# Attention scores as four 64-row products per head, two heads of a pair in the two row halves of TensorE

### What is the reference?

```python
h, d = 64, 8                       # 64 features per head, 8 heads, B = 4, S = 1024, F = 512
q, k, v = (to_heads(x @ W + b) for W, b in ((Wq, bq), (Wk, bk), (Wv, bv)))   # x: layer norm of the input
scores = jnp.einsum('bdsh,bdth->bdst', q, k) / SCALE
weights = jax.nn.softmax(scores, axis=-1)
feats = jnp.einsum('bdst,bdth->bdsh', weights, v)
x = x + feats @ Wo + bo
```

### What does the change do?

q and k are each kept once, with the two heads of a pair in rows 0 to 63 and 64 to 127, as a high plane and a low plane. One copy on VectorE and one subtraction on GpSimd, each over 128 rows, replace two or four of each over 64 rows. The scores of both heads of a pair are issued together at every even unit: per half of the keys four products of 64 rows for each head (high and low of q with high and low of k), the two heads in turn, into the two score buffers. The wait ahead of them is for the exponentials of all earlier units, where it was for all but the last one.

```diff
-            def low_parts(use, count, ops_before):
+            def low_part(use, count):
...
-                parts = q_parts[s] if n < 2 else k_high[s]
-                low = q_parts[s] if n < 2 else k_low[s]
-                for h in range(2):
-                    own, other = slice(h * HD, (h + 1) * HD), slice((1 - h) * HD, (2 - h) * HD)
-                    for m, rows in enumerate((other,) if n < 2 else (own, other)):
-                        nc.gpsimd.tensor_tensor(low[rows, h, tok], qk_full[own, n % 2, :],
-                                                parts[own, h, tok].bitcast(f32), ALU.subtract
-                                                ).then_inc(low_ready, 1)
-                        pool.wait_ge(low_ready, ops_before + ((1 if n < 2 else 2) * h + m + 1))
+                nc.gpsimd.tensor_tensor(parts[:, 1, tok], qk_full[:, n % 2, :], parts[:, 0, tok].bitcast(f32),
+                                        ALU.subtract).then_inc(low_ready, 1)
...
-                for h in range(2):
-                    own, other = slice(h * HD, (h + 1) * HD), slice((1 - h) * HD, (2 - h) * HD)
-                    for rows in ((own,) if n < 2 else (own, other)):
-                        last = nc.vector.tensor_copy(high[rows, h, tok], qk_full[own, n % 2, :])
-                last.then_inc(high_ready, 1)
+                nc.vector.tensor_copy((q_parts if n < 2 else k_parts)[p % 2][:, 0, tok],
+                                      qk_full[:, n % 2, :]).then_inc(high_ready, 1)
...
-                pe.wait_ge(exp_done, b * UNITS + (g + 1))
+                pe.wait_ge(exp_done, b * UNITS + (g + 2))
                 for n in range(2):
-                    for k_part in (k_high, k_low):
-                        last = nc.tensor.matmul(score_psum[:, g % 2, n * NC:(n + 1) * NC],
-                                                q_parts[s][:, h, st * P:(st + 1) * P],
-                                                k_part[s][:, h, n * NC:(n + 1) * NC], start=k_part is k_high,
-                                                stop=k_part is k_low)
-                last.then_inc(scores_done, 1)
+                    for q_part, k_part in ((0, 0), (1, 0), (0, 1), (1, 1)):
+                        for h in range(2):
+                            rows = slice(h * HD, (h + 1) * HD)
+                            last = nc.tensor.matmul(score_psum[:, (g + h) % 2, n * NC:(n + 1) * NC],
+                                                    q_parts[s][rows, q_part, st * P:(st + 1) * P],
+                                                    k_parts[s][rows, k_part, n * NC:(n + 1) * NC],
+                                                    start=q_part + k_part == 0, stop=q_part + k_part == 2)
+                            if n == 1 and q_part + k_part == 2:
+                                last.then_inc(scores_done, 1)
...
-                        scores(g, b)
+                        if g % 2 == 0:
+                            scores(g, b)
```

More of the change, by code:

```diff
@@ L295, in build_attention @@
         probsT = late("probsT", [P, 2, ST, 2, PV_TOKENS])
-        late_parts = [late(n, [P, 2, SEQ], f32r) for n in ("q_parts1", "k_high1", "k_low1")]
+        late_parts = [late(n, [P, 2, SEQ], f32r) for n in ("q_parts1", "k_parts1")]
+        late_pad = late("late_pad", [P, 2, SEQ])
         wq, wk, wv, wo = (sb(n, [P, KT, F]) for n in ("wq", "wk", "wv", "wo"))
@@ L307, in build_attention @@
         qk_full = sb("qk_full", [P, 2, NC])
-        q_parts, k_high, k_low = ([sb(name + "0", [P, 2, SEQ], f32r), late_parts[n]]
-                                  for n, name in enumerate(("q_parts", "k_high", "k_low")))
+        q_parts, k_parts = ([sb(name + "0", [P, 2, SEQ], f32r), late_parts[n]]
+                            for n, name in enumerate(("q_parts", "k_parts")))
         v = sb("v", [P, ST, F])
@@ L392, in build_attention @@
         WEIGHTS_STORED = 16 * 3 * FI
-        def low_ops(n):
-            return n // 4 * 12 + (0, 2, 4, 8)[n % 4]
         def unit(g):
@@ L464, in _ @@
         def _(pool):
-            def low_parts(use, count, ops_before):
+            def low_part(use, count):
                 _, p, n = use
-                s, tok = p % 2, slice(n % 2 * NC, (n % 2 + 1) * NC)
+                tok = slice(n % 2 * NC, (n % 2 + 1) * NC)
+                parts = (q_parts if n < 2 else k_parts)[p % 2]
                 pool.wait_ge(high_ready, count)
-                parts = q_parts[s] if n < 2 else k_high[s]
-                low = q_parts[s] if n < 2 else k_low[s]
-                for h in range(2):
-                    own, other = slice(h * HD, (h + 1) * HD), slice((1 - h) * HD, (2 - h) * HD)
-                    for m, rows in enumerate((other,) if n < 2 else (own, other)):
-                        nc.gpsimd.tensor_tensor(low[rows, h, tok], qk_full[own, n % 2, :],
-                                                parts[own, h, tok].bitcast(f32), ALU.subtract
-                                                ).then_inc(low_ready, 1)
-                        pool.wait_ge(low_ready, ops_before + ((1 if n < 2 else 2) * h + m + 1))
+                nc.gpsimd.tensor_tensor(parts[:, 1, tok], qk_full[:, n % 2, :], parts[:, 0, tok].bitcast(f32),
+                                        ALU.subtract).then_inc(low_ready, 1)
             def scale_of_x1(i, b):
@@ L496, in _ @@
             for n in range(4):
-                low_parts(("qk", 0, n), n + 1, low_ops(n))
+                low_part(("qk", 0, n), n + 1)
             pool.wait_ge(wo_loaded, 32)
@@ L510, in program @@
                         if use[0] == "qk":
-                            low_parts(use, b * QK_ROW + (4 + qk_order[use] + 1),
-                                      b * low_ops(QK_ROW) + low_ops(4 + qk_order[use]))
+                            low_part(use, b * QK_ROW + (4 + qk_order[use] + 1))
                 for i in range(ST + 1):
@@ L576, in _ @@
             for n in range(4):
-                copy_out(("qk", 0, n), None, low_ops(n - 1) if n >= 2 else None)
+                copy_out(("qk", 0, n), None, n - 1 if n >= 2 else None)
             act.wait_ge(values_stored, WEIGHTS_STORED)
@@ L595, in program @@
                         for use in filler[g]:
-                            copy_out(use, b, b * low_ops(QK_ROW) + low_ops(3 + qk_order[use])
+                            copy_out(use, b, b * QK_ROW + (3 + qk_order[use])
                                      if use[0] == "qk" else None)
@@ L637, in normalise, with high_part @@
                                         ALU.mult, ALU.add).then_inc(norm_done, 1)
-            def high_parts(use, b=None):
+            def high_part(use, b=None):
                 _, p, n = use
-                s, tok = p % 2, slice(n % 2 * NC, (n % 2 + 1) * NC)
+                tok = slice(n % 2 * NC, (n % 2 + 1) * NC)
                 dve.wait_ge(emptied[ring_of(b).bank[use]], empty(use, b))
-                high = q_parts[s] if n < 2 else k_high[s]
-                for h in range(2):
-                    own, other = slice(h * HD, (h + 1) * HD), slice((1 - h) * HD, (2 - h) * HD)
-                    for rows in ((own,) if n < 2 else (own, other)):
-                        last = nc.vector.tensor_copy(high[rows, h, tok], qk_full[own, n % 2, :])
-                last.then_inc(high_ready, 1)
+                nc.vector.tensor_copy((q_parts if n < 2 else k_parts)[p % 2][:, 0, tok],
+                                      qk_full[:, n % 2, :]).then_inc(high_ready, 1)
             def copy_out(use, b=None):
@@ L743, in _ @@
             for n in range(4):
-                high_parts(("qk", 0, n))
+                high_part(("qk", 0, n))
             dve.wait_ge(wv_loaded, 32)
@@ L762, in program @@
                             if use[0] == "qk":
-                                high_parts(use, b)
+                                high_part(use, b)
                         if not isinstance(b, int):
@@ L836, in scores @@
             def scores(g, b):
-                p, st, h = unit(g)
+                p, st, _ = unit(g)
                 s = p % 2
                 if g % PER_PAIR == 0:
-                    pe.wait_ge(low_ready, b * low_ops(QK_ROW) + low_ops(4 * (p + 1)))
-                pe.wait_ge(exp_done, b * UNITS + (g + 1))
+                    pe.wait_ge(low_ready, b * QK_ROW + 4 * (p + 1))
+                pe.wait_ge(exp_done, b * UNITS + (g + 2))
                 for n in range(2):
-                    for k_part in (k_high, k_low):
-                        last = nc.tensor.matmul(score_psum[:, g % 2, n * NC:(n + 1) * NC],
-                                                q_parts[s][:, h, st * P:(st + 1) * P],
-                                                k_part[s][:, h, n * NC:(n + 1) * NC], start=k_part is k_high,
-                                                stop=k_part is k_low)
-                last.then_inc(scores_done, 1)
+                    for q_part, k_part in ((0, 0), (1, 0), (0, 1), (1, 1)):
[7 more added lines that the diff above has]
```

(1 more changed line is left out.)

### What does the profiler show before the change?

The page is one execution under the profiler, slowest core; times in us unless marked ns, Lnnn a source line. Parts: engine busy times, 40 slices in busy tenths (PEclk is TensorE's granted clock), DMA queues, the critical chain, the costliest instruction groups (busy, mean ns, idle before and its releaser), DMA issues. The chain is left out here.

```text
span 1917.6 us, 28251 instructions
## 1 busy us (share of the span) xinstructions
PE 1762.1 (92%) x8902; PEld 1185.5 (62%) x8902; DVE 1315.6 (69%) x2003; ACT 1036.7 (54%) x1811; POOL 828.2 (43%) x647
## 2 busy tenths in 40 slices
PE   2899999999998999999999999996999999999995
PEld 2466666556666646666655666754767667667663
DVE  6356666546666645666554666754998998999996
ACT  2235555324555423555533555634778777777775
POOL 0322322403231321332140322123988988988986
PEclk7999999999999999999999999997999999999998
DMA  8100010420001050000032000048102202202101
GB/s 297 72 17 18 12 28 6 127 67 17 17 12 28 16 173 12 23 12 24 11 104 72 1 1 1 1 127 328 45 17 71 87 16 71 87 11 77 44 11 55
DMA packets 74268, 106.40 MB, mean 55 GB/s; under 512 B 7458, under 2 KB 40746, under 8 KB 73258
## 3 DMA queue, kind: packets, MB, share of 16 engines
q1 hardware_dynamic: 74154, 104.95, 16.6%
HBM read 62.72 MB, written 42.21 MB: 55 GB/s over the span
## 5 line engine op out<-in xcount | busy, mean ns | idle before, releaser
L591 ACT ACTIVATE probs<-score_psum,neg_max 128x1024 f32<-128x1024 f32 x256 | 285.2, 1114 | 352.3 <-DVE neg_max L753 339.8
L1289 PE MATMUL ffn_psum<-x_parts,w 128*128 (+1 forms) x1408 | 360.4, 401 | 35.3 <-DMA x_parts<-x_parts_scratch 14.9
L753 DVE TENSOR_REDUCE neg_max<-score_psum 128x1 f32<-128x1024 f32 x256 | 312.4, 1220 | 34.1 <-PE score_psum L845 33.0
L1289 PEld LDWEIGHTS ffn_psum<-x_parts,w 128*128 128x128 f32 x1408 | 257.7, 189 | 124.3 <-DVE part L1230 25.7
L476 POOL TENSOR_TENSOR q_parts<-qk_full,q_parts 64x512 fp32r<-64x512 f32 x64 | 81.4, 1271 | 552.7 <-DVE q_parts L648 550.2
L1110 POOL TENSOR_TENSOR gate_up_sum<-part 128x512 f32<-128x512 f32 x176 | 269.5, 1533 | 94.0 <-DVE part L1230 93.2
L701 DVE COPY probsT<-transpose_psum 128x512 f32<-128x512 f32 x256 | 175.5, 685 | 182.8 <-PE transpose_psum L868 181.7
L868 PE MATMUL transpose_psum<-ident,probs 128*128 128x128 f32 x2048 | 267.3, 273 | 20.1 <-ACT probsT L551 18.2
L1230 DVE SCALAR_TENSOR_TENSOR part<-ffn_psum,consts,part 128x512 f32<-128x512 f32 x352 | 248.1, 741 | 53.1 <-PE ffn_psum L1289 26.1
L868 PEld LDWEIGHTS transpose_psum<-ident,probs 128*128 128x128 f32 x2048 | 234.6, 140 | 79.4 <-issue 56.4
L476 POOL TENSOR_TENSOR k_low<-qk_full,k_high 64x512 fp32r<-64x512 f32 x128 | 163.2, 1275 | 229.8 <-DVE k_high L648 222.3
(11 more groups left out here) (95 smaller groups left out, 2200.8 us busy)
## 6 DMA issues: line engine op xcount, KB each, us to landing
x_parts_scratch<-probs SPq DMA_DIRECT2D x64, 256.0 KB, 2.8
x_parts<-x_parts_scratch SPq DMA_DIRECT2D x7, 2048.0 KB, 7.8
x_in<-in_L_attn_x_dram SPq DMA_DIRECT2D x48, 256.0 KB, 2.6
ffn_values<-stage SPq DMA_DIRECT2D x33, 256.0 KB, 3.4
w<-ffn_values SPq DMA_DIRECT2D x11, 768.0 KB, 15.5
residual<-in_L_attn_x_dram SPq DMA_DIRECT2D x32, 256.0 KB, 2.8
x_scratch<-x_out SPq DMA_DIRECT2D x32, 256.0 KB, 2.1
residual<-x_scratch SPq DMA_DIRECT2D x8, 1024.0 KB, 5.3
```

What stands on the lines that cost most here:

```text
L591: nc.scalar.activation(probs[:, g % PROBS, :], score_psum[:, g % 2, :], ACT.Exp, bias=neg_max[:, g % PROBS, :], accum_out=sums[:, g // PV_ ...
L753: nc.vector.tensor_reduce(neg_max[:, g % PROBS, :], score_psum[:, g % 2, :], AX.X, ALU.max, negate=True).then_inc(max_ready, 1)
L1289: last = nc.tensor.matmul(psum[:, bank, :], w[:, i, which * KT + k, :], x_part(ph.chunk_of(use), part, k), start=part == 0, stop=part == 1)
```

### How fast was the old version?

| | |
|---|---|
| time, median of 3 runs | 1919.27 us (1918.37 to 1920.74) |
| time of the profiled execution | 1919.4 us |
| its span | 1917.6 us |
| TensorE (PE) busy | 1762.1 us, 92% |
| VectorE (DVE) busy | 1315.6 us, 69% |
| ScalarE (ACT) busy | 1036.7 us, 54% |
| GpSimd (POOL) busy | 828.2 us, 43% |
| 300 to 1200 us (attention): PE / DVE / ACT / POOL busy | 869.89 / 534.01 / 410.04 / 230.84 us |

### What was expected?

TensorE was taken as the limit in attention, with room on VectorE and ScalarE. Hand-over +64 us, against 4 us and 19 us of relief, gave about +41 us: 1960 us, range 1905 to 2040; slower 0.70.

### What happened to the run time?

Change in run time: +5.4%.

The changed kernel took 2021.28 us (median of 3 runs, 2021.14 to 2024.41) against 1919.27 us. The ratio is 1.0536, 95% interval 1.0512 to 1.056: 5.4% slower, 102 us more.

A forecast was written before the change was run, and what follows sets the result against it.

The forecast's parts named there:

- the hand-over between score buffers: TensorE between pairs: scores need both exponentials of the pair ahead; 1 us lost on average in 64 of 128 pairs, +64 us.
- a relief by shorter VectorE and GpSimd work: Per k block, one subtraction and one rounding copy replace four each; 4 us before first scores, 19 us over later blocks.
- again eight slots, 1.9 us: Score products on TensorE: a pair's sixteen half-height products, row halves side by side, take 1.9 us, as now for two heads.
- The reason given for the overlap: Weights times v products: 0.115 us each though one lasts 0.382 us, so column halves evidently run side by side.
- The fear that the halves might not overlap at all: Score products: without overlap of row halves each pair costs 1.9 us more, about 2100 us possible; no separate chance given.
- The even spread of 0.3 us over 64 blocks: Later k blocks: 0.3 us allowed for each from lighter VectorE and GpSimd work, 19 us.
- The strongest counter-case: Shorter queues release transposes and maxima 1.3 us earlier per block, fillers hide the hand-over: near 1890 us; chance of faster 0.24.
- The place of the second maximum: VectorE between pairs: a copy of transposed weights usually falls between the two maxima, within a gap of at least 3.6 us.

### Why was the prediction right on the direction and wrong on the size?

The forecast was a loss of 41 us, from 1919 to 1960 us; measured were 102 us. The sum had two terms, a loss at the hand-over between score buffers and a relief by shorter VectorE and GpSimd work, and took the half-height products to cost nothing. What failed are two prices put at nothing: what idle time does to the speed of the work behind it (29 us), and what a group of half-height products costs beyond its eight slots (36 us).

**The main cause: the hand-over between score buffers.** The prediction said that TensorE, the limiting engine, would have to wait because the scores of a pair need both exponentials of the pair ahead, where a head's scores had needed only the one two before. That is the main cause, shown by runs. With the new planes and full-height products (which mix the two heads, and so give a time only), issuing the two heads jointly behind both exponentials raised the time from 1894.35 to 1985.49 us, 92 us of the old kernel's time by the ratios. Letting the first head start behind its old, lighter wait, with the two heads one after the other and not product by product in turn, took it back to 1928.94 us: 56 of the 92 us. The other 36 us are the order that is left, both heads' scores ahead of the other work of TensorE.

The prediction had 64 us for this, as 1 us in each of the 64 pairs without a weights times v product, all of it idle time. The idle time came out at nearly that: TensorE was idle for 135.1 us with head-by-head issue and for 197.4 us with the joint one, 62 us more. That the total fits is in part luck, since it was spread otherwise: 49.9 us of it are 30 waits of 1.7 us on average ahead of scores.

The step that failed is that the sum priced idle time at its own length. The same 8902 matmuls kept TensorE busy for 29 us more, 1786.1 in place of 1756.8 us. The granted clock from 100 to 1200 us was 1.00 with head-by-head issue and 0.97 with the joint one, and eight score products that take 1.94 us at full clock took 3.38 us behind a wait of 2.06 us. From the mean clocks of the two spans, 0.981 and 0.969, 26 us is the estimate for the clock. No run changed the clock by itself, so that the 29 us are the clock is read from the traces.

**The missing term: the half-height products.** The prediction took sixteen half-height products for "again eight slots, 1.9 us", at no cost against the eight full-height ones if the row halves overlap. They do overlap: sixteen take 2.05 us from start to next start, where eight full-height ones take 1.94 us. But 0.17 us more pass between the transposes ahead and the first half-height product, so a pair pays 0.28 us, 36 us over 128 pairs. Changing only the form of the products moved the time by 35.8 us.

The reason given for the overlap did not show it. A weights times v product starts every 0.115 us and lasts 0.382 us, but a full-height score product also lasts longer (0.40 us) than the 0.24 us to the next start, with nothing beside it. What does speak for side-by-side halves are the projections of q, in plain float32 as the weights times v products are. From the timeline of TensorE in the kernel before:

```profile
608.23 3.67 PE L817 MATMUL general_psum<-probsT,v 128*64 128x256 f32 x32 [1.57 <-ACT xnT L531]
611.83 0.44 PE L822 MATMUL general_psum<-ident,recip_wide 128*128 128x128 f32 x2
...
619.62 3.59 PE L801 MATMUL general_psum<-xnT,wq 128*128 128x512 f32 x8
623.05 1.04 PE L868 MATMUL transpose_psum<-ident,probs 128*128 128x128 f32 x8
```

Eight full-width products of 512 columns take 3.43 us to the next start, 0.21 us per 256 columns; the half-width ones of 256 columns take 3.60 us for 32, 0.11 us each.

The fear that the halves might not overlap at all did not come true. Its price was added up too low as well: 1.9 us more in each of 128 pairs is 243 us, which ends near 2200 us and not near 2100.

**The relief was sized about right.** 23 us were allowed for the shorter VectorE and GpSimd work, 4 us of them ahead of the first scores. With the new planes alone, and full-height products with the old waits, the kernel took 1894.35 us, a gain of 26 us; the first scores start at 75.09 us in the changed kernel and at 79.16 us in the one before. The even spread of 0.3 us over 64 blocks is not what the trace shows: the scores waited for GpSimd's low parts 9 times in the kernel before, 10.2 us in all, and with the new planes no such wait is left. The rest of the gain was not traced to single waits. The strongest counter-case named an end near 1890 us. The relief reaches about that time by itself, but with 26 us and not with 1.3 us at each of 64 blocks, which would be 83 us, and the fillers did not hide the hand-over.

The measured parts: -26 us for the planes, +92 us for the joint issue (36 for the order, 56 for the heavier wait and the taking in turn), +37 us for the half-height form, together 103 us; measured 102. The parts are steps from one run to the next between the two kernels, so they add up by construction; what each would cost in another order was not measured.

The place of the second maximum, behind a copy of transposed weights, had been named as a lengthening of the hand-over. It is one, but a small one: with both maxima taken first the changed kernel took 2005.38 us, 0.9% of the old time better.

### What carries over to other kernels?

Packing two small products side by side in the array also ties their consumers together: if both must start at once, both buffers must be free at once, and double buffering between the two is gone. In this kernel issuing the two heads jointly cost 92 us of 1919. Before taking it, count what the limiting engine can do between the last release and the next start, group by group, and not on average. Then add a price for the slower work behind idle time, here 29 us on 62 us of idle time, and one for every group of half-height products, here 0.28 us. The cheaper preparation of the operands was worth 26 us by itself. Whether it can be had with right operands and without the joint issue, for instance by half-height products for one head at a time, was not tried.

### What did the runs show of the hardware?

A short idle stretch can cost more than its length. In the changed kernel one wait of 1.61 us ahead of the scores was followed by sixteen products that took 3.48 us instead of 2.12 us. TensorE's timeline there, and the two windows around it (length, busy time of PE, PEld, DVE, ACT and POOL, then the granted clock, DMA share and GB/s):

```profile
207.71 1.04 PE L858 MATMUL transpose_psum<-ident,probs 128*128 128x128 f32 x8
209.31 1.06 PE L858 MATMUL transpose_psum<-ident,probs 128*128 128x128 f32 x8 [0.56 <-ACT probsT L541]
211.97 3.48 PE L834 MATMUL score_psum<-k_parts,q_parts 64*128 64x512 f32 x16 [1.61 <-ACT probs L581]
```

```profile
208.00:212.00 4.00, 1.83 (x17) 1.39 (x15) 3.14 (x6) 2.96 (x5) 0.00 (x0) 1.00 0.00 0
212.00:216.00 4.00, 4.00 (x20) 2.83 (x21) 0.51 (x1) 0.00 (x0) 1.28 (x1) 0.57 0.00 0
```

In the four microseconds with 1.83 us of TensorE work, nearly all of it transposes between two waits, the clock was still full (2.4 GHz). In the next four, full of work, it was granted at 0.57, so mostly at the lower level of 1.2 GHz. Not every wait does this: a wait of 2.25 us ahead of the scores at 619.56 us of the same run, also behind transposes, was followed by products at full clock (2.12 us). What decides between the two, no run here shows.
